# A pre-norm transformer layer on one core: stacks of Q and K in two transfers, bias adds moved, and the shared PSUM bank served after head 3

**Profiler page.** How to read it: one execution, slowest core, us unless ns; L and a number is a source line. 1 busy time by engine, 2 the same in 40 slices (tenths; PEclk the granted TensorE clock), 3 DMA queues, 4 the chain that set the end, 5 groups by cost and what they waited for, 6 DMA issues and landing times.

```text
span 1855.2 us, 25729 instructions
## 1 busy us (share of the span) xinstructions
PE 1573.1 (85%) x8384; PEld 662.4 (36%) x8384; DVE 1240.9 (67%) x3476; ACT 1089.8 (59%) x2167; POOL 588.4 (32%) x878
## 2 busy tenths in 40 slices
PE   3479798999889998899889998799879998799866
PEld 1223233443334333343334433343334432243232
DVE  2388587668866787568867687567866678567123
ACT  2126465656757476565757476575756566565733
POOL 3534144401534044411434035330444115220300
PEclk9679899999999999899999999899999999899978
DMA  2715724450374234560364323751344503700300
GB/s 84 125 45 88 128 69 84 78 98 13 119 109 78 53 95 79 88 109 13 119 88 84 68 51 94 97 115 15 110 82 78 78 13 119 102 24 0 100 18 23
DMA packets 84598, 140.57 MB, mean 76 GB/s; under 512 B 14192, under 2 KB 66544, under 8 KB 78320
## 3 DMA queue, kind: packets, MB, share of 16 engines
q1 hardware_dynamic: 84464, 138.92, 37.6%
HBM read 87.23 MB, written 50.86 MB: 74 GB/s over the span
## 4 chain that ended last, share of the span: by engine, by line
PE 55%; ACT 13%; DVE 9%; POOL 8%; DMA 8%; issue 6%; SPq 1%; ACTq 0%; POOLq 0%; DVEq 0%
PE ps L850 53%; ACT prob L623 6%; DMA QS<-q_parts_dram 5%; DVE ps L743 3%; POOL prob L516 2%; POOL raw L488 2%; DMA xn<-in_x 2%; ACT prob L676 1%; DVE oT L763 1%; POOL rot L496 1%; DVE mx L747 1%; ACT xn L597 1%; POOL parts L483 1%; ACT osb L615 1%; SPq L382 1%
## 5 line engine op out<-in xcount | busy, mean ns | idle before, releaser
L623 ACT ACTIVATE prob<-ps 128x512 f32<-128x512 f32 (+1 forms) x1280 | 643.9, 562 | 233.9 <-PE ps L850 228.8
L743 DVE CUSTOM_DVE_ANT_0 ps<-ps,mask 128x128 f32<-128x128 f32 (+3 forms) x1024 | 479.6, 516 | 311.1 <-PE ps L850 308.6
L850 PE MATMUL ps<-KS,QS 96*128 96x512 bf16 (+3 forms) x1536 | 459.6, 340 | 121.1 <-DMA QS<-q_parts_dram 68.7
L516 POOL TENSOR_SCALAR_AFFINE_SELECT prob<-prob 128x256 f32<-128x256 f32 (+1 forms) x384 | 198.4, 520 | 964.0 <-ACT prob L623 963.7
L850 PE MATMUL ps<-QS,KS 99*128 99x512 bf16 (+3 forms) x1536 | 442.0, 337 | 55.3 <-ACT prob L623 39.9
L747 DVE TENSOR_REDUCE mx<-ps 128x1 f32<-128x512 f32 x512 | 324.7, 683 | 92.2 <-PE ps L850 90.9
L850 PE MATMUL ps<-prob,V 128*32 128x512 f32 (+3 forms) x3072 | 326.0, 512 | 30.6 <-ACT osb L615 18.5
L850 PEld LDWEIGHTS ps<-KS,QS 96*128 96x128 bf16 x1536 | 144.4, 99 | 484.1 <-DVE mx L743 164.7
L850 PEld LDWEIGHTS ps<-QS,KS 99*128 99x128 bf16 x1536 | 143.4, 99 | 247.0 <-ACT prob L623 150.5
L850 PE MATMUL ps<-oT,w_s 128*128 128x512 f32 x384 | 187.4, 611 | 0.0
L850 PE MATMUL ps<-prob,w_s 64*128 64x256 f32 (+2 forms) x576 | 166.4, 483 | 14.4 <-ACT prob L676 9.1
(11 more groups left out here) (86 smaller groups left out, 1461.5 us busy)
## 6 DMA issues: line engine op xcount, KB each, us to landing
KS<-k_parts_dram SPq DMA_DIRECT2D x192, 128.0 KB, 7.9
QS<-q_parts_dram SPq DMA_DIRECT2D x192, 128.0 KB, 8.7
q_parts_dram<-parts SPq DMA_DIRECT2D x32, 384.0 KB, 2.6
k_parts_dram<-parts SPq DMA_DIRECT2D x32, 384.0 KB, 2.6
heads_dram<-osb SPq DMA_DIRECT2D x24, 512.0 KB, 3.4
xn<-in_x SPq DMA_DIRECT2D x8, 1024.0 KB, 8.3
res<-in_x SPq DMA_DIRECT2D x8, 1024.0 KB, 6.7
out_y<-res SPq DMA_DIRECT2D x8, 1024.0 KB, 5.6
```

The lines of the kernel that those rows point to most:

```text
L516: g.affine_select(out=block_in, in_=block_in, compare_op=ALU.is_ge, fill=0.0, base=0, pattern=[[0, 2], [0, n], [1, P]], channel_multiplier ...
L623: a.activation(prob[:, buffer(b, step, pair), h % 2, 0:w], ps[:, s_bank(n), 0:w], ACT.Exp, scale=float(D) ** -0.5).then_inc(s_free, 1)
L743: v.tensor_tensor_reduce(out=bank, in0=bank, in1=mask[:, off:off + w], scale=1.0, scalar=NEG, op0=ALU.add, op1=ALU.max, accum_out=mx[:, g ...
L850: return t_.matmul(dst, lhsT, rhs, start=first, stop=last)
```

**Timings so far.**

| what | before |
|---|---|
| time, median of 3 runs | 1856.4 us (1852.69 to 1857.93) |
| the profiled execution, its own time | 1857.05 us |
| its span | 1855.2 us |
| mean granted TensorE clock | 0.946 |
| PE busy | 1573.1 us, 85% |
| DVE busy | 1240.9 us, 67% |
| ACT busy | 1089.8 us, 59% |
| POOL busy | 588.4 us, 32% |
| moved by DMA | 140.57 MB, mean 76 GB/s |
| Q or K parts to DRAM, 64 transfers of 384 KB, issue to landing | 2.6 us median |
| K stack bands, 192 transfers of 128 KB | 7.9 us median |
| Q stack bands, 192 transfers of 128 KB | 8.7 us median |

**Reference program.**

```python
# x: (8, 1024, 256); 16 heads of 16; all float32
def attn(x):                                    # per batch element
    q, k, v = split(x @ Wqkv)                   # heads
    q, k = rope(q), rope(k)
    att = softmax(causal(q @ k.T * 16 ** -0.5))
    return (att @ v) @ Wo + bo

def ffn(x):
    gf = global_net(x.mean(axis=1))             # gelu, gelu, sigmoid
    out = x
    for _ in range(3):
        tf = coupling_net(out)                  # 256 -> 256 -> 128 -> 64 -> 1, gelu between
        coupling = 0.1 + adaptive_range * (0.7 * gf + 0.3 * tf - 0.5) * 2.0
        out = out + coupling * twist(out)
    return out

x = x + attn(layernorm(x))
x = x + ffn(layernorm(x))
```

**Change tried.** The parts are written to DRAM once for each of the six bands, with three transfers for each unit of RoPE (one of them writes three copies, one two) where one wrote three parts, so a unit writes 768 KB where it wrote 384 KB. The stack of one head group then comes back in one transfer of 768 KB for K and one for Q, both issued at the first tick, where twelve transfers of 128 KB were issued over three ticks. The rows of a stack lie in another order, the same for Q and K. The bias is added to the residual by POOL in ticks 37 to 39 (3, 2 and 3 blocks) where it was in ticks 35 to 38 (2 each). The buffer of maxima has two halves and is written directly, so one copy for each head group goes. PE and ACT do their work on bank 7 behind head 3 of the tick where it was before head 3, and DVE does its sums from bank 7 in the next tick behind the first quarter of the units where they were ahead of them.

```diff
--- before.py
+++ after.py
@@ -26,8 +26,11 @@
 NEG = -1.0e30
 
 
-Q_PARTS = [0, 0, 1, 1, 0, 2]
-K_PARTS = [0, 1, 0, 1, 2, 0]
+Q_PARTS = [0, 0, 0, 1, 1, 2]
+K_PARTS = [0, 1, 2, 0, 1, 0]
+
+BANDS = [(0, 3), (3, 5), (5, 6)]
+STORED = 16 * len(BANDS)
 ROWS = D * len(Q_PARTS)
 ROWS_S = ROWS + 3
 
@@ -157,7 +160,9 @@
 
 STATS, AGGR, RSTD = {20: range(3), 21: range(3, 6), 22: range(6, 8)}, 23, 24
 APPLY = {25: range(1), 26: range(1, 3), 29: range(3, 5), 32: range(5, 7), 33: range(7, 8)}
-OUT_STORE, RES_LOAD, BO = 29, 32, 35
+OUT_STORE, RES_LOAD = 29, 32
+
+BO = {37: range(3), 38: range(3, 5), 39: range(5, 8)}
 
 LN2_RSTD, LN2_APPLY = {10: 0, 14: 1}, {11: 0, 12: 2, 16: 4, 17: 6}
 
@@ -192,8 +197,8 @@
         def sem(name):
             return ctx.enter_context(nc.semaphore(name))
 
-        q_dram = nc.dram_tensor("q_parts_dram", (3, NG, D, HG, T), BF16, kind="Internal").ap()
-        k_dram = nc.dram_tensor("k_parts_dram", (3, NG, D, HG, T), BF16, kind="Internal").ap()
+        q_dram = nc.dram_tensor("q_stack_dram", (len(Q_PARTS), NG, D, HG, T), BF16, kind="Internal").ap()
+        k_dram = nc.dram_tensor("k_stack_dram", (len(K_PARTS), NG, D, HG, T), BF16, kind="Internal").ap()
         o_dram = nc.dram_tensor("heads_dram", (H, 32, T), F32, kind="Internal").ap()
         r_dram = nc.dram_tensor("recip_dram", (H, T), F32, kind="Internal").ap()
 
@@ -230,8 +235,8 @@
         V = sb("V", [P, 2, TB, H, 32])
         QS = sb("QS", [ROWS_S, NG, HG, T], BF16)
         KS = sb("KS", [ROWS_S, NG, HG, T], BF16)
-        mx = sb("mx", [P, 2, HG, NU])
-        mt = sb("mt", [P, HG, TB])
+        mx = sb("mx", [P, 2, HG, NU - 4])
+        mt = sb("mt", [P, 2, HG, TB])
         shf = sb("shf", [HG * TB, 2, P])
         shp = sb("shp", [HG * TB, 3, P], BF16)
         prob = sb("prob", [P, NP, 2, CW])
@@ -366,21 +371,25 @@
 
             def store_parts(b, u):
                 which, tile, c = rope_tile(u)
-                dram = (q_dram, k_dram)[which]
+                dram, part_of = ((q_dram, Q_PARTS), (k_dram, K_PARTS))[which]
                 sp.wait_ge(rp_p1, 8 * b + u + 1)
                 sp.wait_ge(rp_p2, 8 * b + u + 1)
-                dst = dram[:, 2 * tile:2 * tile + 2, :, :, c * CW:(c + 1) * CW]
-                sp.dma_start(dst.rearrange("p g d j t -> (g d j) p t"), parts[:, u % 2]).then_inc(p_st[u % 2], 16)
-
-            def load_stack(b, g, bands):
+                for first, last in BANDS:
+                    dst = dram[first:last, 2 * tile:2 * tile + 2, :, :, c * CW:(c + 1) * CW]
+                    if part_of[first] == part_of[last - 1]:
+                        src = parts[:, u % 2, part_of[first]].unsqueeze(1).to_broadcast([P, last - first, CW])
+                    else:
+                        src = parts[:, u % 2, part_of[first]:part_of[last - 1] + 1]
+                    sp.dma_start(dst.rearrange("m g d j t -> (g d j) m t"), src).then_inc(p_st[u % 2], 16)
+
+            def load_stack(b, g):
                 if live(b - 1):
                     sp.wait_ge(s_mm, exp_at(b - 1, NS * g + NS - 1, HG - 1))
                 for n in range(2):
-                    sp.wait_ge(p_st[n], 16 * (4 * b + 2 * (g // 2 + 1)))
-                for m in bands:
-                    for stack, dram, part in ((KS, k_dram, K_PARTS[m]), (QS, q_dram, Q_PARTS[m])):
-                        sp.dma_start(stack[D * m:D * (m + 1), g, :, :].rearrange("d j t -> d (j t)"),
-                                     dram[part, g].rearrange("d j t -> d (j t)")).then_inc(stk[g], 16)
+                    sp.wait_ge(p_st[n], STORED * (4 * b + 2 * (g // 2 + 1)))
+                for stack, dram in ((KS, k_dram), (QS, q_dram)):
+                    sp.dma_start(stack[0:ROWS, g, :, :].rearrange("r j t -> r (j t)"),
+                                 dram[:, g].rearrange("m d j t -> d m (j t)")).then_inc(stk[g], 16)
 
             def shift(b, g):
                 sp.wait_ge(p_ord, (NG * b + g + 1) * 4)
@@ -428,8 +437,8 @@
                 if u is not None and live(b + NEXT):
                     store_parts(b + NEXT, u)
                 for first, whose, g in STACKS:
-                    if first <= t < first + 3 and live(b + whose):
-                        load_stack(b + whose, g, (2 * (t - first), 2 * (t - first) + 1))
+                    if t == first and live(b + whose):
+                        load_stack(b + whose, g)
                 if t == OUT_STORE and live(b + PAST):
                     store_out(b + PAST)
                 if t == RES_LOAD and live(b):
@@ -522,9 +531,9 @@
                     split_shift(*turned)
                 if live(b) and t % NS in DIAG:
                     causal(b, t)
-                if live(b) and BO <= t < BO + TB // 2:
+                if live(b) and t in BO:
                     pool.wait_ge(r_ld, 16 * (b + 1))
-                    for n in (2 * (t - BO), 2 * (t - BO) + 1):
+                    for n in BO[t]:
                         g.tensor_tensor(res[:, n], res[:, n], bo_s[:], ALU.add).then_inc(r_bo, 1)
                 if live(b + PAST) and t in LN2_RSTD:
                     c = LN2_RSTD[t]
@@ -585,7 +594,7 @@
                 if u is not None:
                     act.wait_ge(rp_rot, 8 * b + u + 1)
                     if 4 * b + u // 2 > 0:
-                        act.wait_ge(p_st[u % 2], 16 * (4 * b + u // 2))
+                        act.wait_ge(p_st[u % 2], STORED * (4 * b + u // 2))
                     a.activation(parts[:, u % 2, 0], rot[:, u % 2], ACT.Copy).then_inc(rp_p0, 1)
                 u = rope_unit(t, PART1)
                 if u is not None:
@@ -641,9 +650,9 @@
                 norms(b, t)
                 if live(b):
                     exponential(b, t, 2)
-                from_bank7(b, t)
                 if live(b):
                     exponential(b, t, 3)
+                from_bank7(b, t)
 
             def network(b):
                 f = b + PAST
@@ -737,20 +746,22 @@
                 g, j, u = n // AG, n % HG, n % AG // HG
                 i, c, w = UNITS[u]
                 off = CW + P - w
+                dst = mt[:, g % 2, j, u:u + 1] if u < 4 else mx[:, g % 2, j, u - 4:u - 3]
+                if n % AG == 0 and g >= 2:
+                    dve.wait_ge(m_T, g - 1)
                 dve.wait_ge(a_mm, n + 1)
                 bank = ps[:, n % 3, 0:w]
                 if i // 4 == c:
                     v.tensor_tensor_reduce(out=bank, in0=bank, in1=mask[:, off:off + w], scale=1.0,
                                            scalar=NEG, op0=ALU.add, op1=ALU.max,
-                                           accum_out=mx[:, g % 2, j, u:u + 1]).then_inc(a_free, 1)
+                                           accum_out=dst).then_inc(a_free, 1)
                 else:
-                    v.tensor_reduce(out=mx[:, g % 2, j, u:u + 1], in_=bank, axis=AX.X, op=ALU.max)\
+                    v.tensor_reduce(out=dst, in_=bank, axis=AX.X, op=ALU.max)\
                         .then_inc(a_free, 1)
                 if n % AG == AG - 1:
                     m = mx[:, g % 2]
                     dve.wait_ge(a_free, n + 1)
-                    v.tensor_copy(mt[:, :, 0:4], m[:, :, 0:4])
-                    v.tensor_tensor(mt[:, :, 4:8], m[:, :, 4:8], m[:, :, 8:12], ALU.max).then_inc(m_rdy, 1)
+                    v.tensor_tensor(mt[:, g % 2, :, 4:8], m[:, :, 0:4], m[:, :, 4:8], ALU.max).then_inc(m_rdy, 1)
 
             def heads(b, t):
                 for n, (half, q, _, at) in enumerate(PARTS):
@@ -791,8 +802,8 @@
 
             def tick(b, t):
                 k = units_at(b, t)
+                units(share(k, 4, 0))
                 from_bank7(b, t - 1)
-                units(share(k, 4, 0))
                 if live(b + NEXT):
                     rotated(b + NEXT, t)
                 units(share(k, 4, 1))
@@ -919,7 +930,8 @@
             def turn_maxima(b, g):
                 bank7_free()
                 pe.wait_ge(m_rdy, NG * b + g + 1)
-                t_.transpose(ps[0:HG * TB, 7, 0:P], mt[:].rearrange("p j t -> p (j t)"), ident[:]).then_inc(m_T, 1)
+                t_.transpose(ps[0:HG * TB, 7, 0:P], mt[:, g % 2].rearrange("p j t -> p (j t)"), ident[:])\
+                    .then_inc(m_T, 1)
                 bank7["m_cp"] = NG * b + g + 1
 
             def units(k):
@@ -932,7 +944,7 @@
                 g, j, u = n // AG % NG, n % HG, n % AG // HG
                 i, c, w = UNITS[u]
                 if n % AG == 0:
-                    pe.wait_ge(stk[g], 16 * 2 * len(Q_PARTS) * (n // AB + 1))
+                    pe.wait_ge(stk[g], 16 * 2 * (n // AB + 1))
                 if n >= 3:
                     pe.wait_ge(a_free, n - 2)
                 mm(ps[:, n % 3, 0:w], QS[0:ROWS, g, j, i * P:(i + 1) * P],
@@ -988,9 +1000,9 @@
                 if live(b):
                     scores(b, t, 2)
                 units(share(k, 4, 2))
-                into_bank7(b, t)
                 if live(b):
                     scores(b, t, 3)
+                into_bank7(b, t)
```

**Estimate beforehand.** The prediction took PE as the bound, with only its idle time to win. From 1856 us it took 7 us for the stack waits and 8 us for bank 7, giving about 1841 us, range 1815 to 1866 us.

**Outcome.** The edit saved 4.3% of the run time.

The changed kernel takes 1774.91 us (median of 4 runs, 1767.84 to 1783.64) against 1855.32 us of the kernel before on the same chip. The ratio is 0.9569, with a 95% interval of 0.9523 to 0.9615. That is 4.3% or 80 us faster, where 1841 us were forecast and the range ended at 1815 us. The profiled execution of the kernel after is the slowest of its four.

A forecast was written before the change was run, and what follows sets the result against it.

The forecast's parts named there:

- What bounds the kernel: PE, busy 1573.1 of 1855.2 us; only its idle time can be won, the largest wait being 68.7 us for stacks.
- The load needs 12 to 15 us at 105 to 128 GB/s: Q and K stack load in two transfers: lands 1 to 4 us earlier; 0 to 2 us gained per frame, about 7 us in all.
- The doubled store and the bias adds ahead of the last part: Before the stack load: the 768 KB store costs about 2 us more, three bias adds 2.1 us, so it begins later.
- The reciprocals behind the stack: Reciprocals come 2 to 3 us after the whole stack; DVE's product waits for them, taking back most of the earlier landing.
- Bank 7 behind head 3: Frees ACT before its fourth exponential and starts the heads' copy sooner; about 8 us of PE's 39.9 and 18.5 us waits go.
- The later bias adds: On POOL, three bias adds now ahead of the last part cost 0.7 us each, 2.1 us, delaying the stack load.

**Why the prediction was wrong.**

**Main cause of the result.** The stacks of Q and K were loaded to 16 neighbouring partitions at a time, and the DMA engines, busy all the time, then moved only 117 to 134 GB/s. The change spreads each transfer over 96 partitions, and the engines, as busy, move 261 GB/s. With nothing changed but the partitions that each of the twelve loads writes, the kernel before went from 1854.33 to 1795.93 us, and PE's waits for stacks from 68.7 to 17.4 us. With twelve loads to neighbouring partitions put back in the kernel after, it took 1847.15 us. So where the rows land is worth 58 us alone, and 72 us inside the full change.

**What bounds the kernel: right.** PE was named as the bound and the 6.8 us of each frame for the stack as the largest wait. In the run with the spread rows these waits fell by 51.3 us, of a span that became 57.8 us shorter.

**"The load needs 12 to 15 us at 105 to 128 GB/s": the step that failed.** The prediction read 1.57 MB in 20 us, found the queue full, and took the rate as one that the new transfers would keep, so it gave the stack waits 7 us of gain; they fell by 47.9 us. DMA engines that are busy all the time say that they are the limit, not that their rate is fixed. Nor was the queue full to the end: of the 20 us the engines' share was 0.89 in the first 14 and 0.54 in the last 6, and the mean rate was 112 GB/s. The change also reorders the rows of the stack, and the prediction does not price this. In the profiled frame the stack was there 9.5 us behind its first issue. The Trainium skill, page "SBUF — State Buffer", section "Door 1: The DMA port swizzle", says that a transfer's bandwidth depends on how many of 16 memory ports its partitions reach, and gives 104 GB/s measured for partitions 0 to 15, which reach four. The 117 to 134 GB/s here, other transfers included, are near it, and the gain when each load writes every sixth partition agrees with it; the traces do not show the ports themselves.

**The doubled store and the bias adds ahead of the last part: right in kind.** The forecast had the load begin 4 us later by them. In the frame looked at, three bias adds (2.09 us) do stand ahead of the last part, as priced, and from the end of that part to the first load 5.8 us pass where it was 2.7 us: 3.1 us more, where 2 us were priced. The faster load makes up for this: PE has the stack 15.3 us behind that part, where it was 22.9 us.

**The reciprocals behind the stack: right at the old rate, small at the new one.** The forecast had DVE wait for them and lose most of the gain. DVE's waits for them were 27.4 us before and 31.3 us after; one, in the frame looked at, cost PE 2.85 us. With neighbouring partitions put back in the kernel after, they were 100.7 us.

**The clock was left out.** Behind the wait that was looked at (6.71 us) the granted clock stood at 0.50, and a matmul of 512 columns took 0.63 instead of 0.38 us. With the spread rows alone PE was busy 12.6 us less for the same work (1560.5 against 1573.1 us), a fifth of what that run gained. The prediction priced only the idle time. In the profiled execution of the full change the busy time is only 3.6 us less (1569.5 us), with a mean granted clock of 0.954 where the spread rows alone had 0.961.

**Bank 7 behind head 3: forecast 8 us, measured 4 us alone and 20.8 us in the full change.** The bank 7 moves (PE and ACT serve the shared bank behind head 3, and DVE does its sums from it a quarter of the units later) did to PE's waits for exponentials and for the copy of the heads what the prediction said. They fell from 58.4 to 49.4 us when the moves were made in the kernel before, from 63.8 to 55.6 us on top of the spread rows, and from 68.6 to 58.8 us inside the full change. Between the kernels before and after they look unchanged (58.4 and 58.8 us) only because the rest of the change had raised them. What was wrong is to take this as the gain in time. In the kernel before, with these 9 us less of waiting, PE was busy 10.3 us longer at a lower mean granted clock (0.936 against 0.946), and 4 us were left.

**The later bias adds: priced as a cost, but a gain together with the bank 7 moves.** On top of the spread rows the bank 7 moves gave about 0.5% (ratio 0.9633 against 0.9685, with intervals that touch). The later bias adds (POOL's, in ticks 37 to 39 instead of 35 to 38) then gave another 16.7 us (1792.9 to 1776.17 us). DVE's product of the heads and their reciprocals had ended 1.1 us behind POOL's last operation beside it, however early it started. With four bias adds beside it, it took 4.97 us and PE waited 3.0 us for the maxima behind it; without them it took 2.23 us and PE waited 0.3 us. The stretch of the frame with this product became 3.5 us shorter, 2.1 us of it idle time of PE and 1.5 us busy time, with the mean granted clock at 1.00 where it was 0.96. The Trainium skill, page "SBUF — State Buffer", section "Who interferes with whom", says that a VectorE instruction with two SBUF inputs and a GpSimd instruction that reads SBUF exclude each other; the product's end 1.1 us behind POOL's last operation, wherever the two overlap in the rows shown, agrees with that.

**What stays open.** The later bias adds without the bank 7 moves gave nothing that can be seen: the full change without bank 7 took 1795.75 us, the spread rows alone 1795.93 us. There the product took 1.22 us with nothing of POOL beside it, and PE did not wait for it. But the same stretch took 40.5 us, with PE busy 36.7 us at a mean granted clock of 0.92, where the full change has 37.0 us, 33.9 us and 1.00; so most of what bank 7 gives there is clock, and what made it fall without the moves was not followed. Nor was it followed why the bank 7 moves make the stretch between the maxima of groups 2 and 3 some 3 us longer (57.8 to 60.7 us on top of the spread rows) and the one ahead of it 3 us shorter (60.4 to 57.4 us). The direct maxima buffer, the two transfers and the sixfold store were not tried alone, but the kernel with the spread rows, the bank 7 moves and the later bias adds and without these three has the ratio of the full change within the intervals (0.9548 and 0.9569).

**What to carry to other kernels.**

When the DMA engines are full, divide bytes by time for that stretch before taking the rate as given, and look at which partitions each transfer writes. Here a load of 16 rows was best laid over partitions far apart, which is open wherever the order of rows is free, as it is in a sum over the contraction axis. A diff that regroups transfers often moves where they land as well, so price each of the two. Price a wait on the bound engine together with the clock behind it: a wait that goes can give back busy time too, and one that comes can take it. And look for a VectorE operation that takes longer than its twins: what GpSimd does beside it may be all there is to move.

**What the runs showed of the hardware.**

- Sixteen rows of 8 KB written to neighbouring partitions: 117 to 134 GB/s, other transfers included, in windows of 5 us of the load with a DMA share of 0.89 to 1.05. Spread over 96 partitions: 261 GB/s at 1.04 with two transfers of 768 KB, and 255 GB/s at 0.89 with twelve of 128 KB that each write every sixth partition. The median time from issue to landing of these 128 KB, time behind others included, fell from 7.9 us (K) and 8.7 us (Q) to 2.8 us, and the main queue's share of the DMA engines' time from 37.6% to 26.0% for the same bytes.
- Storing twice as much gave no loss and no gain that can be seen: 165.70 MB in place of 140.57 MB, at ratios of 0.9569 and 0.9548 with overlapping intervals.
- PE's idle times of 6.71 us (the kernel before) and 6.32 us (neighbouring rows in the kernel after) were followed by some 5 us at a granted clock of 0.50. Behind an idle time of 3.05 us (spread rows and bank 7, the wait for the maxima) the next 5 us had 0.66.
- DVE's product of 128x1024 float32 took 4.97 us beside four bias adds and a subtraction on POOL, 3.65 us when it started 1.3 us later beside the same, 2.23 us beside the subtraction alone, and 1.22 us with nothing of POOL beside it. In the first three it ended 1.1 us after POOL.
